# Expert stages of a hybrid block: weighted values by halves of a row, and another share of the products for GpSimd

**Profile.** The page is one execution under the profiler, slowest core; times in us unless marked ns, Lnnn a source line. Parts: engine busy times, 40 slices in busy tenths (PEclk is TensorE's granted clock), DMA queues, the critical chain, the costliest instruction groups (busy, mean ns, idle before and its releaser), DMA issues. The chain is left out here.

```text
span 2769.5 us, 40603 instructions
## 1 busy us (share of the span) xinstructions
PE 2297.8 (83%) x15191; PEld 1110.9 (40%) x15232; DVE 1988.8 (72%) x3776; ACT 1474.9 (53%) x2007; POOL 889.5 (32%) x946
## 2 busy tenths in 40 slices
PE   6887589999999999778655974999999999874695
PEld 2333344344344343446543751223222222264474
DVE  7999877677777776746683327899999999467232
ACT  6776355546456445333522221788888888652231
POOL 4666311011101101210264443660633510135444
PEclk8999789999999999899867995999999999976898
DMA  3000011011110110000212322213031130021233
GB/s 111 0 0 0 20 31 31 8 31 24 23 25 16 31 24 9 3 4 1 82 36 81 91 87 62 48 32 58 13 57 34 28 61 14 14 86 37 86 94 127
DMA packets 234915, 112.04 MB, mean 40 GB/s; under 512 B 179040, under 2 KB 219232, under 8 KB 234720
## 3 DMA queue, kind: packets, MB, share of 16 engines
q1 hardware_dynamic: 225504, 90.29, 14.2%
q0 software_dynamic: 9216, 19.15, 2.0%
HBM read 32.42 MB, written 35.03 MB: 24 GB/s over the span
## 5 line engine op out<-in xcount | busy, mean ns | idle before, releaser
L2664 DVE TENSOR_REDUCE full_mxh<-full_p 128x1 f32<-128x512 f32 x1024 | 622.8, 678 | 33.1 <-PE full_p L2755 33.1
L2599 ACT ACTIVATE full_PT<-full_p 128x1024 f32<-128x1024 f32 x512 | 524.2, 1024 | 132.7 <-PE full_p L2767 120.5
L2755 PE MATMUL full_p<-full_KT,full_QT 48*128 48x512 bf16 x1024 | 349.9, 396 | 20.3 <-issue 15.5
L1044 DVE TENSOR_TENSOR mqa_sums<-mqa_sums,mqa_pT 128x1024 f32<-128x1024 f32 x224 | 308.9, 1419 | 55.8 <-ACT mqa_pT L950 43.4
L950 ACT ACTIVATE mqa_pT<-mqa_pS 128x1024 f32<-128x1024 f32 x224 | 220.7, 1023 | 215.2 <-PE mqa_pS L1205 143.8
L2784 PE MATMUL full_pO<-full_PT,full_V 128*9 128x256 f32 x4096 | 317.8, 382 | 10.7 <-ACT full_OT L2581 7.7
L2767 PE MATMUL full_p<-full_QM,full_KT 64*128 64x512 bf16 x1024 | 310.5, 384 | 0.8 <-DMA full_QM<-full_Q 0.8
L1205 PE MATMUL mqa_pS<-mqa_qT,mqa_kT 128*128 128x512 f16 x1152 | 279.6, 381 | 6.9 <-ACT mqa_pT L950 5.6
L859 POOL TENSOR_TENSOR mqa_q<-mqa_qn,mqa_q 128x1024 f16<-128x1024 f32 x32 | 76.7, 2397 | 602.4 <-DVE mqa_q L1020 602.4
L1827 ACT ACTIVATE moe_QKV<-moe_ps 128x512 f32<-128x512 f32 (+1 forms) x192 | 99.3, 526 | 264.9 <-PE moe_ps L2189 263.4
L1224 PE MATMUL mqa_pO<-mqa_pT,mqa_kv 128*64 128x512 f32 x896 | 218.4, 609 | 0.0
(11 more groups left out here) (430 smaller groups left out, 3829.2 us busy)
## 6 DMA issues: line engine op xcount, KB each, us to landing
moe_rows<-rows_in SPq DMA_DIRECT2D x32, 264.0 KB, 4.3
moe_W<-in_moe_w SPq DMA_DIRECT2D x32, 256.0 KB, 3.3
parts<-zeros SPq DMA_DIRECT2D x32, 256.0 KB, 4.2
rows_in<-zeros SPq DMA_DIRECT2D x20, 264.0 KB, 4.9
moe_HA<-parts SPq DMA_DIRECT2D x8, 512.0 KB, 6.5
moe_odd<-parts SPq DMA_DIRECT2D x8, 512.0 KB, 7.2
parts<-moe_y,moe_place POOLq DMA_INDIRECT x160, 2.2
moe_rows<-rows_in SPq DMA_DIRECT2D x16, 132.0 KB, 4.4
```

The source lines that it names most:

```text
L1044: dve.tensor_tensor(total, total, exps(g, half), ALU.add).then_inc(s["summed"], 1)
L2599: act.activation(PT[:, j % 4, :], p2[:, 2 * (j % 2):2 * (j % 2) + 2, :].rearrange("p a c -> p (a c)"), ACT.Exp).then_inc(s["exped"], 1)
L2664: dve.tensor_reduce(mxh[:, u % 2, j // 2, 1 - j % 2, half:half + 1], bank_of(key), AX.X, ALU.max)\
L2755: pe.matmul(bank_of(key), QT[rows, b % 2, pr, bass.ts(qt, P)], KT[rows, b % 2, pr, bass.ts(half, 512)], start=True, stop=True).then_inc(s[ ...
```

**Old kernel.**

| what | value |
|---|---|
| time, median of 3 (lowest to highest) | 2768.92 us (2768.14 to 2771.08) |
| the profiled execution: time, span | 2771.2 us, 2769.5 us |
| mean granted TensorE clock | 0.914 of full speed |
| PE busy | 2297.8 us (83%) |
| DVE busy | 1988.8 us (72%) |
| ACT busy | 1474.9 us (53%) |
| POOL busy | 889.5 us (32%) |

**Computes.**

```python
def _forward(hidden_states, ...):            # S, B, H = 4, 1024, 128 here: attention runs over S
    ln1 = _ln(hidden_states, ln1_weight, ln1_bias)
    qkv = (ln1 @ qkv_weight.T).reshape(S, B, N_KV, (Q_PER_KV + 2) * HEAD_DIM)
    q = ...; k = jnp.repeat(...); v = jnp.repeat(...)
    scores = jnp.einsum('sbhd,tbhd->bhst', q, k) / jnp.sqrt(jnp.float32(HEAD_DIM))
    causal = jnp.tril(jnp.ones((S, S), bool))
    attn = jax.nn.softmax(jnp.where(causal[None, None], scores, NEG), axis=-1)
    attn_out = jnp.einsum('bhst,tbhd->sbhd', attn, v).reshape(S, B, H)
    hidden_after_attn = hidden_states + attn_out @ proj_weight.T
    x = _ln(hidden_after_attn, ln2_weight, ln2_bias).reshape(-1, H)
    probs = jax.nn.softmax(x.astype(jnp.float32) @ router_weight, axis=-1)
    top_p, top_i = jax.lax.top_k(probs, TOP_K)
    top_p = top_p / jnp.sum(top_p, -1, keepdims=True)
    ...                                       # slots in order of expert, rows over the capacity dropped
    act = jax.nn.gelu(jnp.einsum('ech,ehf->ecf', exp_in, moe_w1), approximate=False)
    exp_out = jnp.einsum('ecf,efh->ech', act, moe_w2).reshape(N_EXP * cap, H)
    ...                                       # weighted, added back to the tokens
    return hidden_after_attn + moe.reshape(S, B, H)
```

**Modification.** The weighted values of a row are made in two passes, c = 0 and c = 1, each over half of the row's eight tiles in every buffer, with a signal after each pass; the turn C of half c waits for pass c alone. POOL keeps one of the three products of row 2, and VectorE makes the other two, after it has chosen the experts of row 0 and before it makes their slots. VectorE's products of row 3 move from behind the slots of row 1 to ahead of them.

```diff
--- before.py
+++ after.py
@@ -1492,7 +1492,7 @@
     CH = ((0, 4), (4, 4), (8, 2))
     NJ = BTILES
     RT = NJ * NKV * 2
-    POOL_PRODUCTS = {1: (), 2: (0, 1, 2), 3: (0,)}
+    POOL_PRODUCTS = {1: (), 2: (0,), 3: (0,)}
     WIPES = ex.TOP * TOKENS // (4 * P)
     POOL_VALUES = {1: (0,), 2: (), 3: ()}
     with ExitStack() as ctx:
@@ -1581,9 +1581,11 @@
         def product(eng, r, t):
             return eng.tensor_tensor(heads(buffer_of(r)[:, t]), queries(r), keys(t), ALU.mult)
 
-        def weighted(eng, r, t):
+
+        def weighted(eng, r, t, c):
+            x = slice(c * NJ * NKV // 2, (c + 1) * NJ * NKV // 2)
             w = E[:, r, t * RT:(t + 1) * RT].rearrange("p (x r o) -> p x r o", r=2, o=1).to_broadcast([P, NJ * NKV, 2, HD])
-            return eng.tensor_tensor(heads(buffer_of(r)[:, t]), w, vals(t), ALU.mult)
+            return eng.tensor_tensor(heads(buffer_of(r)[:, t])[:, x], w[:, x], vals(t)[:, x], ALU.mult)
 
         def normed_row(eng, dst, r, k, which):
             t = r * NJ + k
@@ -1698,9 +1700,10 @@
 
                 def values(r):
                     pool.wait_ge(s["weighed"], r)
-                    for t in POOL_VALUES[r]:
-                        ins = weighted(pool, r, t)
-                    ins.then_inc(s["valued_pool"], 1)
+                    for c in range(2):
+                        for t in POOL_VALUES[r]:
+                            ins = weighted(pool, r, t, c)
+                        ins.then_inc(s["valued_pool"], 1)
 
                 def send(r):
                     pool.wait_ge(s["slotted"], r + 1)
@@ -1884,10 +1887,11 @@
                     step(dve.reciprocal(den[:], den[:]))
                     dve.tensor_tensor(by_key(E[:, r], n), by_key(E[:, r], n), same(den[:], n), ALU.mult).then_inc(s["weighed"], 1)
                     dve.wait_ge(s["weighed"], r)
-                    for k in range(n):
-                        if k not in POOL_VALUES[r]:
-                            ins = weighted(dve, r, k)
-                    ins.then_inc(s["valued_dve"], 1)
+                    for c in range(2):
+                        for k in range(n):
+                            if k not in POOL_VALUES[r]:
+                                ins = weighted(dve, r, k, c)
+                        ins.then_inc(s["valued_dve"], 1)
 
                 def attended(r):
                     dve.wait_ge(s["hid_made"], r + 1)
@@ -1973,14 +1977,15 @@
                 scale_row(0)
                 weights(1)
                 choose(0)
+                products(2)
                 slots(0)
                 scores(2)
                 attended(1)
                 scale_row(1)
                 weights(2)
                 choose(1)
+                products(3)
                 slots(1)
-                products(3)
                 scores(3)
                 attended(2)
                 scale_row(2)
@@ -2068,9 +2073,9 @@
                         if r == 0:
                             pe.wait_ge(s["v_copied"], 1)
                         else:
-                            pe.wait_ge(s["valued_dve"], r)
+                            pe.wait_ge(s["valued_dve"], 2 * (r - 1) + c + 1)
                             if POOL_VALUES[r]:
-                                pe.wait_ge(s["valued_pool"], r)
+                                pe.wait_ge(s["valued_pool"], c + 1)
                         for j in range(4):
                             for t in range(r + 1):
                                 ins = pe.matmul(bank[:, bass.ts(j, P)], buffer_of(r)[:, t, bass.ts(4 * c + j, D)], core.ident[:],
```

**After the run.** The edit saved 0.59% of the run time.

| | before | after |
|---|---|---|
| time, median (lowest to highest) | 2768.92 us (2768.14 to 2771.08) | 2753.49 us (2752.59 to 2755.57) |
| ratio after/before, 95% interval | | 0.9941 (0.993 to 0.9953) |
| profiled execution: time, span | 2771.2, 2769.5 us | 2753.94, 2752.2 us |
| mean granted TensorE clock | 0.914 | 0.920 |
| DVE busy | 1988.8 us | 1985.9 us |

The kernel became 15.4 us faster by the medians; 2754.5 us had been forecast.

The account below looks back on a forecast made before the run. In both expert stages, interleaved VectorE and TensorE row work until row 2's slots was taken as the bound. Gains of 8 us (last stage) and 6.5 (first), 14.5 together, gave 2754.5 us, range 2749 to 2761.

Parts of the forecast that it names:

- the stretch of row 1: Both expert stages: with one POOL product instead of three, TensorE's idle time before its turns mostly goes; 4 to 5 us each.
- Two mechanisms: TensorE idles 5.04 us for POOL's three products; a VectorE operation beside them takes 2.44 us instead of 0.2.
- The two products on VectorE: They cost VectorE about 2.4 us, inside its wait of 4.00 us for the counts, which shrinks.
- Row 2: Halves bring nothing behind the routed rows; products moved ahead of the slots use VectorE's idle 1.81 us: 1 to 1.8 us.
- Row 3: TensorE idled 1.49 us for values before its turns; the first half ends that: 1.4 us. Split operations' 0.3 us is hidden.
- The end: Each stage ends a fixed time after row 2's slots; POOL idled 12.98 us before them, so its scatters start earlier.
- The strongest way to the other side: VectorE's two products and split operations, slowed beside POOL, delay slots 2 us more than turns gain, both stages: 2773 us; slower 0.02.

**Why the forecast of 2754.5 us came out.**

The measured time was 2753.49 us, 15.4 us below the kernel before; 14.5 us had been forecast. In what follows the products are those of queries and keys, the values are the values weighted by the softmax, the turns are TensorE's transposes of them, the choice is VectorE's choice of two experts for each token, the counts are TensorE's matmul behind it, and the slots are what VectorE makes from the counts. The first turn is TensorE's first turn of row 0 in a stage.

**The main cause is the stretch of row 1 in both expert stages.** Before, GpSimd made three products of row 2 (7.06 us in the last stage) and only then its weighted value of row 1, on which TensorE's turns waited 5.3 and 5.04 us; VectorE waited for the counts behind these turns. The forecast put 4 to 5 us on this in each stage; the slots of row 0 came 3.95 and 5.74 us earlier. About 0.5 us of the 5.74 is there before the change acts: the choice of row 0 begins 21.10 us after the first turn instead of 21.65. With the two products moved to VectorE and nothing else changed, the kernel took 2762.21 us (ratio 0.997, interval 0.9958 to 0.9981), and its stretches up to the last scatter were 10.1 us shorter of the 15.4. TensorE's wait fell by 4.6 us in each stage, to 0.74 and 0.39; the forecast had 4.9 from a value ready 4.7 us sooner. The halves took the rest of that wait, which brought nothing, since VectorE by then set the slots.

**Two mechanisms make up that stretch, as the forecast had it.** One is the queue: with GpSimd's value put ahead of its three products, TensorE's turns of row 1 began with no wait. The other is that VectorE stalls beside GpSimd's products: in the same run two small operations of the choice took 2.06 and 2.31 us where others of that size take 0.2, the counts waited 2.23 us for the choice, and the kernel stayed at 2765.01 us, 5.7 us below the kernel before, ratio 0.998 (0.9971 to 0.999). With GpSimd's value given to VectorE and the three products left, TensorE waited 4.46 and 4.73 us for VectorE instead, and the kernel took 2766.97 us. By the medians neither does as much as taking two products away (8.0 us), but the three intervals overlap (moving two products: ratio 0.9958 to 0.9981; giving the value to VectorE: 0.9977 to 0.9996); that the stalls are the difference rests on the traces.

The Trainium skill, page "SBUF — State Buffer", section "Who interferes with whom", says that a VectorE instruction with two SBUF inputs contends with a GpSimd instruction that reads SBUF, and that one with at most one SBUF input does not (outside certain fast modes). The traces agree: with the value ahead of the products, three operations of the choice with both inputs in SBUF took 0.53, 2.06 and 2.31 us and ended at 1367.22, 1369.57 and 1371.91 us, each 0.09 us after one of the three products (1367.13, 1369.48 and 1371.82), while a reduction (one input) and a subtraction with one input in PSUM took 0.22 and 0.23 us beside them.

**The two products on VectorE were to fit inside its wait for the counts, of which some would remain. That step was off**, though it cost little: the turns ended so much earlier that no wait remained. In the last stage the counts were ready 1.3 us before VectorE began the slots, in the first 0.5 us. The length of the turns themselves moved both ways. In the last stage they took 6.55 us before, at a granted clock of 0.56 of full speed, and 5.20 us after, at 0.72; in the first stage 5.19 us before, at 0.72, and 5.99 us after, at 0.62 (1.2 GHz would be 0.5 and 2.4 GHz 1). TensorE had idled over 5 us ahead of the turns in both stages before, so these runs do not tie the clock to that idle time. Before the change the turns set the slots, so the 6.55 us are part of why the last stage gained more than the first; after it VectorE's products set them.

**Row 2.** The forecast gave the halves nothing there, since TensorE is still busy with the routed rows when the values are made; the turns begin with no idle time before and after the change. With the values in one pass again, the stretch from the slots of row 0 to the scores of row 3 changed by 0.1 us more and 0.2 less, which agrees. For the products of row 3, moved ahead of the slots of row 1 into an idle time, it gave 1 to 1.8 us; from the slots of row 0 to the scores of row 3 the stages gained 1.1 and 1.6 us. With these products put back behind the slots, that stretch took 1.14 and 0.98 us more. The price, slots of row 1 2.4 and 3.1 us later than with the products behind them, falls on nobody: GpSimd idled 11.05 us before the scatters of row 2.

What the forecast did not see is a stall in the same stretch. GpSimd's product of row 3 holds up one small operation of VectorE, which takes 3.06 and 2.94 us before the change and 2.78 and 2.79 after, where it takes 0.2 elsewhere. Before, this lay inside VectorE's wait for the counts; now that the wait is filled, it delays the scores of row 3. An estimate from these rows: without it the slots of row 1 and the scores would come some 2.4 us earlier in each stage, and if VectorE made that product itself (1.17 us, as its three take 3.50) some 1.2 us would be left. No run tried it.

**Row 3.** Forecast 1.4 us a stage, from an idle time of 1.49 us ahead of the turns. The stretch from the scores of row 3 to the slots of row 2 became 1.75 and 1.32 us shorter. With the values in one pass again, that idle time came back in both stages, the turns began 1.65 and 1.45 us later behind the start of the scores, and the two stages together took 3.9 us more; the part of it beyond the later start is turns that ran longer. The split operations took 0.3 us more in row 2 (3.81 us for 3.50) and 0.4 in row 3 (5.02 for 4.63), about the 0.3 that the forecast had; in row 3 VectorE still waited 3.40 and 4.07 us for the counts, so it was hidden there.

**The end.** The forecast took the gain at the slots of row 2 to be the gain at the end of the stage, since GpSimd had idled 12.98 us before the scatters that follow. The distances from these slots to the last scatter are equal within 0.03 us, and the gains at the last scatter, 6.83 and 8.58 us, add up to 15.41 us. The forecast had 6.5 and 8.

**The strongest way to the other side** in the forecast was that VectorE's two new products would run beside GpSimd's work and stall, for 2773 us. They did not: they took 2.36 us in each stage, as two take alone, since GpSimd had finished its value and idled until the slots of row 0 were there.

**What to carry to other kernels.**

- An operation that another engine waits for should not stand in a queue behind work that is needed much later; but reordering the queue is only part of it when the engine is GpSimd and the work reads SBUF. Its products stalled VectorE's two-input operations, wherever they stood: the order alone gave 5.7 us, taking two of three products away 8.0 us (the intervals overlap).
- Work moved onto a loaded engine is nearly free where it fills that engine's wait for another. Count that wait as it will be after the change, since the change may shorten it: here 4.00 us became none. A stall that was hidden in such a wait also begins to count once the wait is filled.
- Splitting an operation so that its consumer can start on a half is worth no more than the consumer's idle time ahead of it: nothing behind a busy TensorE or where another engine sets the next step, about 1.5 us where TensorE had idled 1.5.

**What the runs showed of the hardware.**

The stalls go both ways and have the length of the other engine's instruction. VectorE's operation of 128x1024 took 1.22 us alone; two of them took 6.57 us beside three GpSimd products. GpSimd's product takes 2.35 us (7.06 for three), and these three took 8.19. A small operation of VectorE (0.2 us alone) ends with the product beside it and took up to 3.06 us; it can start before the product's recorded start and still end with it (2495.24 against 2495.76 us, last stage before). GpSimd's value of 1.95 us took 2.99 when it began 0.05 us after VectorE's of 1.23 us. Issuing an indirect DMA on GpSimd is touched as well. Timeline of the kernel before, last stage, row 2:

```profile
2486.82 0.96 POOL L1709 DMA_INDIRECT rows_in<-moe_X,moe_slot_in  x1 [0.30 <-issue]
2487.03 0.56 DVE L1885 TENSOR_TENSOR moe_E<-moe_E,moe_den 128x384 f32<-128x384 f32 x1
...
2487.62 3.50 DVE L1586 TENSOR_TENSOR moe_even<-moe_E,moe_QKV 128x1024 f32<-128x1024 f32 x3
2488.08 1.59 POOL L1709 DMA_INDIRECT rows_in<-moe_X,moe_slot_in  x1 [0.30 <-issue]
...
2489.98 1.97 POOL L1709 DMA_INDIRECT rows_in<-moe_X,moe_slot_in  x1 [0.30 <-issue]
```

Beside VectorE's large two-input operations an issue of 0.96 us takes 1.59 and 1.97 us. With each value split in two, only one issue of this stretch was slowed in the last stage, to 1.44 us, and none in the first. That it is the same contention was not tried apart.
